# Attention walk: the crossing between parts spread over two visits, group numbers read earlier, maxima loaded by SyncE

### Which function is being tuned?

```python
xl = (x @ Wl + bl).reshape(n, H, C)
xr = (x @ Wr + br).reshape(n, H, C)
e = jax.nn.leaky_relu(xl[src] + xr[dst], NEG_SLOPE)
logits = jnp.einsum('ehc,hc->eh', e, att)
m = jax.ops.segment_max(logits, dst, num_segments=n)
p = jnp.exp(logits - jax.lax.stop_gradient(m)[dst])
denom = jax.ops.segment_sum(p, dst, num_segments=n)
alpha = p / (denom[dst] + 1e-16)
out = jax.ops.segment_sum(xl[src] * alpha[:, :, None], dst, num_segments=n)
```

### Which lines change?

Group numbers of a turn are read ahead of the softmax pieces in the turns that stand by themselves. At a crossing the join is cut in two: `compare` (the shift of maxima) runs after the collection in the visit with u = 0, `join` and `hold` after weighing and reducing in the visit with u = 1, so ScalarE's exponentials (`scales`) come one visit later too. Small VectorE operations that do not depend on each other no longer wait for each other. The per-edge maxima of a part are loaded by SyncE, the weights still by ScalarE.

```diff
--- before.py
+++ after.py
@@ -1322,7 +1322,7 @@
 
         @block.vector
         def _(dve):
-            here = []
+            here, loaded_for = [], [None]
             step_no = [0]
 
             def step(ins):
@@ -1343,7 +1343,7 @@
 
                 g = i * RING + u
                 half = u % 2
-                if not u:
+                if not u and not (isinstance(i, int) and loaded_for[0] == i):
                     here[:] = groups_of(nc, m, mybir.EngineType.DVE, i)
                 rows = rows_at(m, here[u])
                 tiles = prod(half)[:, :, :, 0:D]
@@ -1382,28 +1382,41 @@
                 to = acc[:, bass.ds(blk, 1), :].rearrange("p a w -> p (a w)")
                 nc.vector.tensor_tensor(to, to, sums(u % 2), ALU.add).then_inc(s("acc"), 1)
 
-            def join(q):
-
-                own, held = acc[:, bass.ds(block_of(m, dve, RING * opens[q]), 1), :].rearrange("p a w -> p (a w)"), m.held
+            def pieces(q):
+                own = acc[:, bass.ds(block_of(m, dve, RING * opens[q]), 1), :].rearrange("p a w -> p (a w)")
+                return own, m.held
+
+            def compare(q):
+
                 tops, shift = m.join[:, 0:2, :], m.join[:, 2:4, :]
                 most, none = m.join[:, 4, :], m.join[:, 5, 0:2]
-                scale = shift
                 top, flag = slice(cols + heads, cols + 2 * heads), slice(acc_w - 1, acc_w)
-                for n, t in enumerate((own, held)):
-                    step(nc.vector.tensor_scalar(none[:, n:n + 1], t[:, flag], -1.0, BIG, ALU.add, ALU.mult))
-                    step(nc.vector.tensor_scalar(tops[:, n, :], t[:, top], none[:, n:n + 1], None, ALU.add))
+                both = pieces(q)
+                for n, t in enumerate(both):
+                    ins = nc.vector.tensor_scalar(none[:, n:n + 1], t[:, flag], -1.0, BIG, ALU.add, ALU.mult)
+                step(ins)
+                for n, t in enumerate(both):
+                    ins = nc.vector.tensor_scalar(tops[:, n, :], t[:, top], none[:, n:n + 1], None, ALU.add)
+                step(ins)
                 step(nc.vector.tensor_tensor(most, tops[:, 0, :], tops[:, 1, :], ALU.max))
-                step(nc.vector.tensor_tensor(shift, tops, most.unsqueeze(1).to_broadcast([P, 2, heads]), ALU.subtract))
-                dve.sem_inc(s("shifted_join"), 1)
+                nc.vector.tensor_tensor(shift, tops, most.unsqueeze(1).to_broadcast([P, 2, heads]), ALU.subtract
+                                        ).then_inc(s("shifted_join"), 1)
+
+            def join(q):
+
+                most, scale = m.join[:, 4, :], m.join[:, 2:4, :]
+                top, flag = slice(cols + heads, cols + 2 * heads), slice(acc_w - 1, acc_w)
+                own, held = both = pieces(q)
                 dve.wait_ge(s("scales"), q)
-                for n, t in enumerate((own, held)):
+                for n, t in enumerate(both):
                     e = scale[:, n, :]
                     body = t[:, 0:cols].rearrange("p (h c) -> p h c", h=heads)
-                    step(nc.vector.tensor_tensor(body, body, e.unsqueeze(2).to_broadcast([P, heads, D]), ALU.mult))
-                    step(nc.vector.tensor_tensor(t[:, cols:cols + heads], t[:, cols:cols + heads], e, ALU.mult))
+                    nc.vector.tensor_tensor(t[:, cols:cols + heads], t[:, cols:cols + heads], e, ALU.mult)
+                    ins = nc.vector.tensor_tensor(body, body, e.unsqueeze(2).to_broadcast([P, heads, D]), ALU.mult)
+                nc.vector.tensor_copy(own[:, top], most)
+                step(ins)
+                nc.vector.tensor_tensor(own[:, flag], own[:, flag], held[:, flag], ALU.max)
                 step(nc.vector.tensor_tensor(own[:, 0:cols + heads], own[:, 0:cols + heads], held[:, 0:cols + heads], ALU.add))
-                step(nc.vector.tensor_copy(own[:, top], most))
-                step(nc.vector.tensor_tensor(own[:, flag], own[:, flag], held[:, flag], ALU.max))
 
             def hold(q):
 
@@ -1427,7 +1440,8 @@
                 for h in range(heads):
                     ins = nc.vector.tensor_tensor_scan(by_head[1][:, h, :], new, by_head[0][:, h, :], -BIG,
                                                        ALU.add, ALU.max)
-                step(ins)
+                step_no[0] += 1
+                ins.then_inc(s("v"), 1)
 
             def ways(q):
                 _, _, _, _, new, end, _ = part(q)
@@ -1437,6 +1451,7 @@
 
                 run, _, _, by_head, _, end, reach = part(q)
                 back = slice(None, None, -1)
+                dve.wait_ge(s("v"), step_no[0])
                 for h in range(heads):
                     ins = nc.vector.tensor_tensor_scan(by_head[1][:, h, back], end[:, back], by_head[1][:, h, back], -BIG,
                                                        ALU.add, ALU.max)
@@ -1477,6 +1492,9 @@
                                                ).then_inc(s("maxima"), 1)
 
             def special(t, u):
+                if not u and t < TURNS:
+                    here[:] = groups_of(nc, m, mybir.EngineType.DVE, t)
+                    loaded_for[0] = t
                 if t - 1 in closes:
                     q = closes.index(t - 1)
                     if u == 0:
@@ -1487,14 +1505,6 @@
                         across(q)
                 if t - 2 in closes and u == 1:
                     settle(closes.index(t - 2))
-                if t - LAG in opens[1:] and not u:
-                    q = opens.index(t - LAG)
-                    collect(t - LAG - 1, RING - 1)
-                    dve.wait_ge(s("acc"), RING * opens[q] + 1)
-                    if q > 1:
-                        join(q - 1)
-                    hold(q)
-
             def body(i, u, lo, q):
                 si = i - LAG
                 if lo < TURNS:
@@ -1508,11 +1518,20 @@
                         reduce(i - 1, RING - 1)
                 elif lo == TURNS and not u:
                     reduce(TURNS - 1, RING - 1)
+                crossed = lo - LAG in opens[1:]
+                if crossed and u == 1:
+                    if q > 1:
+                        join(q - 1)
+                    hold(q)
                 if lo >= LAG:
                     if u:
                         collect(si, u - 1)
-                    elif lo > LAG and lo - LAG not in opens:
+                    elif lo > LAG:
                         collect(si - 1, RING - 1)
+                if crossed and not u:
+                    dve.wait_ge(s("acc"), RING * opens[q] + 1)
+                    if q > 1:
+                        compare(q - 1)
             nc.vector.tensor_copy(att_row, m.att3[:, layer, :]).then_inc(s("rows_set"), 1)
             nc.vector.memset(m.zeros, 0.0).then_inc(s("rows_set"), 1)
             nc.vector.memset(m.from_row[:, 0, 0:1], -BIG)
@@ -1522,6 +1541,7 @@
             stretches(dve, body, special)
             collect(TURNS - 1, RING - 1)
             dve.wait_ge(s("acc"), RING * TURNS + 1)
+            compare(n_parts - 1)
             join(n_parts - 1)
 
         @block.scalar
@@ -1575,9 +1595,8 @@
                             act.wait_ge(s("rhs"), RING * closes[q - 2])
                             act.wait_ge(s("extra"), 3 * RING * closes[q - 2])
                         count = RING * (closes[q] - opens[q])
-                        for to, d in ((m.w_part, m.prob_d), (m.m_part, m.max_d)):
-                            act.dma_start(to[:, q % 2, 0:count, :], edges_of(d, q)).then_inc(s("weights"), 16)
-                if t - LAG in opens[2:] and not u:
+                        act.dma_start(m.w_part[:, q % 2, 0:count, :], edges_of(m.prob_d, q)).then_inc(s("weights"), 16)
+                if t - LAG in opens[2:] and u == 1:
                     scales(opens.index(t - LAG) - 1)
 
             def scales(q):
@@ -1693,10 +1712,18 @@
                         store(i - 1, RING - 1)
                 elif lo == TURNS and not u:
                     store(TURNS - 1, RING - 1)
+            def special(t, u):
+                if t - 2 in closes and u == 3:
+                    q = closes.index(t - 2)
+                    sp.wait_ge(s("out"), 32 * (q + 1))
+                    if q > 1:
+                        sp.wait_ge(s("extra"), 3 * RING * closes[q - 2])
+                    count = RING * (closes[q] - opens[q])
+                    sp.dma_start(m.m_part[:, q % 2, 0:count, :], edges_of(m.max_d, q)).then_inc(s("weights"), 16)
             load_turned(0, 0)
             load_turned(0, 1)
             load_hot(0, 0)
-            stretches(sp, body)
+            stretches(sp, body, special)
 
 
 def transformer_out(nc, m):
```

### What does the profiler show before the change?

The page is one execution under the profiler, slowest core; times in us unless marked ns, Lnnn a source line. Parts: engine busy times, 40 slices in busy tenths (PEclk is TensorE's granted clock), DMA queues, the critical chain, the costliest instruction groups (busy, mean ns, idle before and its releaser), DMA issues. The chain is left out here.

```text
span 9083.8 us, 173711 instructions
## 1 busy us (share of the span) xinstructions
PE 7217.4 (79%) x30975; PEld 5470.9 (60%) x30976; DVE 6102.0 (67%) x11094; ACT 1221.2 (13%) x5089; POOL 5021.6 (55%) x5672
## 2 busy tenths in 40 slices
PE   0899969899999777775457888876788876688886
PEld 0899969888888444442135666653566654466664
DVE  1333346588885577771047889956889975788896
ACT  0222221100001000000011111120111111111111
POOL 0777730077763588881037766506767622776660
PEclk9999999899998899997669999978999996999997
DMA  9444446455553233337647777625777752677772
GB/s 43 104 119 122 120 109 187 135 153 154 154 153 90 64 110 110 110 110 275 266 112 194 208 202 200 190 63 166 205 205 205 204 141 86 187 212 201 201 202 70
DMA packets 1397364, 1394.65 MB, mean 154 GB/s; under 512 B 735957, under 2 KB 986574, under 8 KB 1396932
## 3 DMA queue, kind: packets, MB, share of 16 engines
q1 hardware_dynamic: 928212, 753.13, 29.4%
q0 software_dynamic: 163424, 409.43, 18.1%
q10 hardware_dynamic: 305424, 228.61, 8.1%
HBM read 1068.57 MB, written 322.01 MB: 153 GB/s over the span
## 5 line engine op out<-in xcount | busy, mean ns | idle before, releaser
L668 POOL DMA_INDIRECT gx<-table_g,gi x2352 | 2503.4, 1064 | 1092.5 <-issue 678.3
L1627 PE MATMUL ps<-work,ohT 128*128 128x273 f32 x5280 | 1457.4, 422 | 456.5 <-DVE work L1374 289.6
L1627 PEld LDWEIGHTS ps<-work,ohT 128*128 128x128 f32 x5280 | 1056.4, 204 | 983.3 <-issue 692.2
L1609 PE MATMUL ps<-rows,oh 128*128 x5280 | 1331.5, 397 | 148.9 <-issue 65.2
L1609 PEld LDWEIGHTS ps<-rows,oh 128*128 128x128 f32 x5280 | 1037.1, 200 | 436.2 <-issue 270.8
L2157 POOL TENSOR_SCALAR oh<-gx,lin 128x196 f32<-128x196 f32 x1176 | 887.8, 774 | 81.7 <-POOL lin L2153 81.1
L668 POOL DMA_INDIRECT gx<-table_r,gi x784 | 743.3, 948 | 307.0 <-issue 193.4
L1612 PE MATMUL ps<-gx,ident 128*128 x1320 | 711.9, 621 | 238.4 <-POOLq L645 237.1
L1882 PE MATMUL ps<-work,oh 128*128 128x272 f32 x3520 | 861.0, 398 | 40.1 <-issue 25.5
L668 POOL DMA_INDIRECT gx<-table_t,gi x784 | 741.4, 946 | 267.1 <-issue 215.0
L2168 PE MATMUL ps<-oh 128*128 128x196 f32 x2352 | 670.6, 367 | 220.8 <-DVE oh L2135 215.9
(11 more groups left out here) (333 smaller groups left out, 9186.9 us busy)
## 6 DMA issues: line engine op xcount, KB each, us to landing
oh<-hotT_d SPq DMA_DIRECT2D x660, 256.0 KB, 3.3
ohT<-hot_d SPq DMA_DIRECT2D x660, 256.0 KB
dense_d<-big SPq DMA_DIRECT2D x588, 98.0 KB
dense_d<-big ACTq DMA_DIRECT2D x588, 98.0 KB
hotT_d<-ohT SPq DMA_DIRECT2D x220, 256.0 KB
hot_d<-oh ACTq DMA_DIRECT2D x220, 256.0 KB, 2.0
oh<-hot_d SPq DMA_DIRECT2D x220, 256.0 KB, 2.7
ohT<-hotT_d SPq DMA_DIRECT2D x220, 256.0 KB
```

The source lines that it names most:

```text
L668: pool.indirect_dma_start(m.gx[:, u, k, 0:w], None, table, bass.IndirectOffsetOnAxis(m.gi[:, odd, u * K + k:u * K + k + 1].bitcast(U32), 0 ...
L1609: ins = nc.tensor.matmul(to[:, k * cols:(k + 1) * cols], m.oh[:, u, k, :], rows, start=not near or k == far, stop=not near)
L1627: ins = nc.tensor.matmul(sums(half), m.ohT[:, half, k * P:(k + 1) * P], rhs(half)[:, k, :], start=(k == 0), stop=(k == K - 1))
```

### How long did it take before?

| what | value |
|---|---|
| median of 3 runs | 9070.87 us |
| profiled execution, its own time | 9085.53 us |
| its span in the trace | 9083.8 us |
| VectorE busy | 6102.0 us (67%) |
| TensorE matmuls busy | 7217.4 us (79%) |
| GpSimd busy | 5021.6 us (55%) |
| ScalarE busy | 1221.2 us (13%) |
| GpSimd gather of the walks (gx<-table_g) | 2352 issues, 2503.4 us busy |
| GpSimd gather held until ScalarE's copy (big L1541) | 280.8 us, 87 times, longest 8.7 us |

### What was expected?

VectorE and the gather on GpSimd were taken to bound the attention walks together. Crossings 36 us, scans 8 us and 1 us at each walk's end, less about 10 us, gave 37 us: 9034 us, range 8980 to 9080 us.

### Did it help?

Run time went down by 0.52%.

| | before | after |
|---|---|---|
| median of 8 runs each | 9076.92 us (9069.2 to 9101.56) | 9036.17 us (9008.9 to 9055.17) |
| ratio to before | | 0.9948, 95% interval 0.9929 to 0.9967 |
| profiled span | 9083.8 us | 9047.8 us |
| the three walks in the trace | 4351.7 us | 4293.0 us |
| start of the first walk in the trace | 4662.1 us | 4685.2 us |

The kernel is 40.7 us faster by medians. The two profiled spans differ by 36.0 us, but the stages ahead of the first walk, which the change does not touch, took 23.1 us longer in the profiled execution of after.

The account below looks back on a forecast made before the run.

Parts of the forecast that it names:

- 10 us for later one-hot loads: In the walks: one-hot loads on SyncE's queue come later, taking about 10 us off the gain.
- a third of 25 us, since the gather sets the pace: At the softmax scans: early reading of group numbers frees 25 us, of which a third, 8 us, is won.
- 46.1 us over 39 places: Before VectorE's first products: idle time in which group numbers are read, some 21 us of it at the crossings.
- 1.92 us behind the hold: At a crossing, between hold and first product: VectorE waits 1.92 us while group numbers are read.
- 2 us won at each: At the 18 crossings: 2 us won per crossing, 36 us in all.
- up to 3.5 us each: At the 18 crossings: the change removes up to 3.5 us of VectorE's time at each, 63 us.
- the hazard: At a crossing: maxima land near 8616, as the join ends; with the join moved away, the first weighing waits for them.
- 1 us at each: At each walk's end: 1 us won.
- the strongest way to the other side: SyncE's queue: maxima no sooner, one-hot loads held 4 us at 21 parts; 84 us lost against some 50 won, about 9105 us.

### Why the total was right and its parts were not

The main cause of the gain of 40.7 us is that VectorE reads the group numbers of a turn into its registers before its long pieces of work and no longer behind them. With this alone (and the wait for the forward scan moved along with it) the kernel took 9032.19 us, ratio 0.9946 to before; the whole change took 9036.17 us, ratio 0.9948. The rest of the change adds up to nothing measurable: dropped waits inside the join win, the moved join loses, SyncE's load gives a part of that back.

**The forecast of 37 us won, to 9034 us, was met at 9036.17, in part by luck.** It added 36 us at the crossings, 8 us at the scans and 3 us at the walks' ends, and took off 10 us for later one-hot loads. In the traces the three walks became 58.8 us shorter, not 37: 30.7 us from the first maxima scan of each part to the last operation that settles it, 13.3 us in the stretches with 15 of the 18 crossings, 15.8 us in the stretches to the walks' ends, less about 1 us lost at their starts. The scans and the ends were forecast too low and the crossings too high, and the medians moved less than the walks in the one trace of each kernel. The interval of the ratio, 0.9929 to 0.9967, holds both 37 and 58.8 us.

**Scans: "a third of 25 us, since the gather sets the pace" was the step that failed most.** The stretches from scan to settling became 30.7 us shorter in the change, 35.0 us with the early reading alone, not 8. Two things were wrong in it. First the size of the gap: the forecast took the share that the profile puts under "issue" (46.1 us over 39 places) and gave 21 us of it to the crossings, where it is 29.5 us at 15 places; but the gap was 1.9 us (2.3 us twice) behind each of the 18 forward scans that products follow, whatever its label. All scans' gaps came to 35.3 us, those behind the holds to 29.6. Second the discount: these 64.9 us fell to 6.1 us with the early reading and the walks became 57.2 us shorter, nearly one for one (47.9 us by medians). The gather's unbroken rows in parts of the walk did not mean that it held VectorE there. Its own wait for ScalarE's release of the ring, 280.8 us before, fell to 210.5 us with the early reading, as if it had been running ahead in VectorE's pauses.

**What the gap was made of was right for the most part.** The forecast took 1.92 us behind the hold for the reading of group numbers. The instructions that read them fill the time from 8615.63 to 8617.10 us of the trace before, 1.47 us; the remaining 0.42 us stay with the numbers read ahead, and address arithmetic and waits for semaphores of the product itself stand in them. They are not the wait for the hold's last copy: at the three crossings where weighing follows the hold instead of a product, the gap is 0.03 us. Behind the scans even the 0.42 us are gone (-0.08 us), since the change also moved the scan's wait; that is worth some 9 us by an estimate from this difference over 18 places, and no run has it apart.

**Crossings: "2 us won at each" was wrong in its cause.** The forecast counted all 18 alike, up to 3.5 us each; but 3 have no join, and at 3 others no product follows. In the stretches with the other part's scans behind them, which hold 15 crossings, the change wins 13.3 us, 0.9 us each. Step by step: early reading wins 21.9 us, the dropped waits 12.4 us, the moved join loses 33.1 us, SyncE's load wins 12.1 us back. The forecast had named the hazard (once the join is moved away, the first weighing waits for the maxima) and then priced it too low. With the join moved and both loads on ScalarE the kernel took 9044.85 us, and VectorE waits 108.6 us ahead of weighing over 18 crossings, against 23.3 us with the join in one piece; the join had filled time that now stands empty. With the join in one piece and both loads on ScalarE the kernel took 9005.54 us. With the join moved and both loads issued one visit earlier that wait fell to 32.2 us and the kernel took 8985.2 us, ratio 0.9894; the same early loads with the join in one piece left 9004.98 us. So the split of the join is worth about 20 us by medians (26.3 us in the walks), but only once the loads are early enough, and as the change has it, it costs more than it brings.

The moved join left something on the table that the forecast did not see. VectorE also reads block numbers around a crossing, each time behind completed work. In the kernel after the change these gaps are 0.84 to 1.2 us behind the hold (16.0 us over 18), 0.8 us ahead of the shift of maxima (14.5 us over 18, walk ends included) and 0.77 us between join and hold (11.5 us over 15). That is 42.0 us in all, against 28.4 us before; no run reads them early.

**Walk ends: "1 us at each" was too small.** There the change wins 15.8 us over three, 5.3 us each. No products are left at the last crossing, and the move alone accounts for 10.2 us of it; which step of the move does is not shown.

**SyncE's load: the strongest way to the other side did not come.** It said that one-hot loads held up by 4 us at each part would cost 84 us. The hold-up came: the load behind the maxima took 6.74 us to issue, and TensorE's wait for oh<-hotT_d rose from 56.0 to 136.8 us. But with that load alone moved the kernel took 9072.83 us, ratio 0.9988 (0.9976 to 1.0): of 83.4 us that TensorE waited more, VectorE's wait for TensorE ahead of the first product took up 8.0 us, and 8.6 us fell away ahead of the weighing. With the join moved it took up more. There VectorE's wait ahead of weighing is 53.9 us with two queues and 108.6 us with one, 3.0 us less per crossing, but its wait for TensorE is 401.6 us against 358.6, so 43.0 of the 54.7 us won are handed back. The forecast's 10 us for later one-hot loads was too low for the change as it stands.

The Trainium skill, page "DMA: Bandwidth & Descriptors", section "Issuing engines are not separate DMA queues", says that starting DMAs from several engines at once saves only the sequencer's time to start them. The traces are in keeping with it. With both loads on ScalarE and the join moved, the issue of the second ended 4.2 us after the start of the first and the pair had landed after 14.5 us; with one load on each engine it was 1.8 and 11.7 us (medians of 21). The pair landed 2.8 us sooner, and 2.4 us of that are the earlier issue. The same page, section "Queues, rings and completion order", says that each DMA engine takes turns between the queue rows that have work; no run here separates this from the earlier issue of the second load.

What stays open: the intervals of the change and of its twin with the load on ScalarE overlap, so the 13.0 us that the traces give to SyncE's load are not shown by the times. How much of the moved join's loss is its reading of block numbers is not shown either. And no run here explains why the stages ahead of the walks took 23.1 us longer in one profiled execution.

### What carries over to other kernels?

When a gap has the same length at every pass, 1.92 us here, count its places by the instruction behind it and not by what the profile says ended it, look in it for the sequencer's own instructions, and read registers before long pieces of work, not behind them. Before work is moved out of a pause, look at what else ends in that pause: the join hid a load, and moving it paid only after the load had been issued one visit earlier (9044.85 to 8985.2 us). A longer wait of one engine says little by itself; see how much of it the next engine takes up. Of some 85 us more on TensorE, VectorE took up 8.0 us where the join filled its time, and 43.0 us where the join had been moved.

### What did the runs show of the hardware?

Four group numbers read into VectorE's registers behind a completed piece cost 1.47 us of idle engine (one load of 0.35 us, then four steps of 0.27 us), and nothing visible when other work was queued ahead. One block number read in the same way left gaps of 0.77 us and more.

Waiting for the engine's own last operation left a gap of 0.03 us where nothing was read or worked out behind it.

Behind a load of 512 KB the next DMA issued by the same engine took long to issue. Behind the weights' load on ScalarE the maxima's load took a median of 3.97 us; on SyncE the maxima's load took 0.38 us and the load behind it 6.74 us (median of 21, longest 8.25), where the one-hot loads' median is 0.34.
